# A quantised feed-forward stage behind an mLSTM layer: whole-tile products, another floor for the largest value, and six of eight transposes of the rounded h moved from TensorE to transposing DMA

## What was changed

Gate and up product of a tile are now two PSUM tensors of 1,024 columns, with one Silu and one multiply each, the gate of the next tile being formed right after the up product of this one. The scale for rounding h is 127 / max(largest |h|, a floor that is known from x), so it no longer waits for the inverse root; that only enters the output scale, which GpSimd forms for two tiles at a time. For tiles 0 to 5, a transposing DMA on SyncE's queue turns the rounded 128x1024 float16 h from SBUF to SBUF. Nothing takes the 1536 off there: the down product gets a ninth matmul, of -1536 with the column sums of w3, which are formed once. w3 is held in float16. Tiles 6 and 7 are transposed on TensorE as before. The down product stands three tiles behind, and there are fewer of the keep-warm matmuls, whose results nobody reads.

```diff
-LAG = 4
+LAG = 3
 Y_BANK = (7, 5)
-TLAG = 3
+TLAG = 2
...
-        bank = [ctx.enter_context(nc.psum_tensor(f"bank{i}", [P, 512], F32)) for i in range(8)]
+        wide = [ctx.enter_context(nc.psum_tensor(f"wide{i}", [P, 1024], F32)) for i in range(2)]
+        bank = [wide[i // 2][:, i % 2 * 512:(i % 2 + 1) * 512] for i in range(4)]
+        bank += [ctx.enter_context(nc.psum_tensor(f"bank{i}", [P, 512], F32)) for i in range(4, 8)]
         bank16 = [b[:, :].bitcast(F16) for b in bank]
...
-        w3q = sb("w3q", [P, JF, E], BF16)
+        w3q = sb("w3q", [P, JF, E], F16)
...
-        sil = D
+        sil = sb("sil", [P, 2, FF])
...
+        hqT = sb("hqT", [P, 2, FF], F16)
+        ones = sb("ones", [P, P], F16)
+        minus_round = sb("minus_round", [GROUP, P], F16)
+        w3sum = sb("w3sum", [GROUP, E], F16)
...
+            def turn_h(t):
+                sp.wait_ge(s["hq_ready"], t + 1)
+                if t >= 2:
+                    sp.wait_ge(s["down_done"], t - 1)
+                sp.dma_start_transpose(hqT[:, t % 2, :].rearrange("p (k c) -> p k c", c=P), hq[:, t % 2, :]
+                                       ).then_inc(s[("turned_even", "turned_odd")[t % 2]], 16)
+            for t in range(TILES + LAG):
+                if t < TILES - 2:
+                    turn_h(t)
+                if t >= LAG:
+                    store(t - LAG)
...
-            def inverse_rms(t):
-                pool.wait_ge(s["ss_ready"], t + 1)
-                pool.wait_ge(s["c_ready"], group_of(t) + 1)
-                link(g.tensor_scalar(fs[:, 1, t:t + 1], fs[:, 0, t:t + 1], ts[:, 9, t:t + 1], RMS_EPS,
-                                     ALU.mult, ALU.add))
-                link(g.tensor_tensor(fs[:, 2, t:t + 1], fs[:, 1, t:t + 1], nhalf[:, 0:1], ALU.pow))
-                g.tensor_tensor(fs[:, 3, t:t + 1], fs[:, 2, t:t + 1], ts[:, 8, t:t + 1], ALU.mult
-                                ).then_inc(s["rn_ready"], 1)
+            def output_scales(p):
+                c = slice(2 * p, 2 * p + 2)
+                pool.wait_ge(s["ss_ready"], 2 * p + 2)
+                pool.wait_ge(s["qs_ready"], 2 * p + 2)
+                link(g.tensor_tensor(fs[:, 1, c], fs[:, 0, c], ts[:, 9, c], ALU.mult))
+                link(g.tensor_scalar(fs[:, 2, c], fs[:, 1, c], 1.0, RMS_EPS, ALU.mult, ALU.add))
+                link(g.tensor_tensor(fs[:, 1, c], fs[:, 2, c], nhalf[:, 0:2], ALU.pow))
+                link(g.tensor_tensor(fs[:, 2, c], fs[:, 1, c], ts[:, 8, c], ALU.mult))
+                link(g.tensor_tensor(fs[:, 1, c], fs[:, 2, c], fs[:, 4, c], ALU.mult))
+                g.tensor_scalar(ts[:, 10, c], fs[:, 1, c], Q_EPS, wm3[:, 0:1], ALU.max, ALU.mult).then_inc(s["os_ready"], 1)
 
             def quantise_h(t):
                 pool.wait_ge(s["qs_ready"], t + 1)
                 if t >= 2:
-                    pool.wait_ge(s["hT_ready"], t - 1)
+                    pool.wait_ge(s[("turned_even", "turned_odd")[t % 2]], 16 * (t // 2))
                 g.tensor_scalar(hq[:, t % 2, :], hb[:, t % 4, :], fs[:, 6, t:t + 1], ROUND16, ALU.mult, ALU.add
                                 ).then_inc(s["hq_ready"], 1)
-            def scale_out(t):
-                pool.wait_ge(s["clip_ready"], t + 1)
-                pool.wait_ge(s["wmean_ready"], 3)
-                g.tensor_scalar(ts[:, 10, t:t + 1], fs[:, 5, t:t + 1], wmean[:, 2:3], 1.0 / QMAX, ALU.mult, ALU.mult
-                                ).then_inc(s["os_ready"], 1)
 
...
+            pool.wait_ge(s["wmean_ready"], 3)
+            link(g.tensor_scalar(wm3[:, :], wmean[:, 2:3], 1.0 / QMAX, 0.0, ALU.mult, ALU.add))
             for i in range(TILES + LAG):
-                if i < TILES:
-                    inverse_rms(i)
-                if 1 <= i < TILES - 1:
-                    quantise_h(i - 1)
-                    scale_out(i - 1)
-                if i == TILES - 1:
-                    scale_out(i - 1)
-                if i == TILES:
-                    scale_out(i - 1)
-                if i == 0:
-                    scales_of_x(1)
-                if i == 1:
-                    inverse_root(2)
                 if i == 2:
                     quantise_x(range(HALF + 2, TILES))
                     scales_of_x(2)
+                if i % 2 == 0 and 2 <= i <= TILES:
+                    output_scales(i // 2 - 1)
+                if i < TILES - 2:
+                    quantise_h(i)
+                if i == 0:
+                    scales_of_x(1)
+                    inverse_root(2)
...
+            def gate_silu(i):
+                act.wait_ge(s["sx_ready"], group_of(i) + 1)
+                act.wait_ge(s["gate_done"], i + 1)
+                if i >= 2:
+                    act.wait_ge(s["h_ready"], i - 1)
+                a.activation(sil[:, i % 2, :], wide[0][:, :], ACT.Silu, scale=ts[:, 7, i:i + 1]
+                             ).then_inc(s["sil_ready"], 1)
...
+            gate_silu(0)
             for i in range(TILES + LAG):
-                if i < TILES:
-                    act.wait_ge(s["sx_ready"], group_of(i) + 1)
-                    for f in range(2):
-                        act.wait_ge(s["up_done"], 2 * i + f + 1)
-                        a.activation(sil[:, f, :], bank[2 * f][:, :], ACT.Silu, scale=ts[:, 7, i:i + 1]
-                                     ).then_inc(s["sil_ready"], 1)
-                t = i - TLAG
-                if 0 <= t < TILES and t % 2 == 0:
-                    act.wait_ge(s["hT_ready"], t + 1)
-                    if t >= 2:
-                        act.wait_ge(s["down_done"], t - 1)
-                    a.activation(hqT[:, t % 2, :], bank16[(4, 6)[t % 2]], ACT.Copy, bias=-ROUND16
-                                 ).then_inc(s["hqT_even"], 1)
                 if i == 1:
                     evacuate_xT()
+                if i + 1 < TILES:
+                    gate_silu(i + 1)
+                if i == 1:
+                    centre_x(2)
                 if i == 2:
-                    centre_x(2)
+                    quantise_x(range(HALF, HALF + 2))
+                if i == 2:
+                    act.wait_ge(s["w3sum_laid"], 1)
+                    a.activation(w3sum[:, :], bank[6][0:GROUP, 0:E], ACT.Copy).then_inc(s["w3sum_ready"], 1)
+                if i == TILES:
+                    evacuate_hT(i - TLAG)
+                if i == TILES - 1:
+                    quantise_h(i - 1)
                 if i < TILES:
-                    act.wait_ge(s["h_ready"], 2 * i + 2)
-                    if i:
-                        act.wait_ge(s["ss_ready"], i)
-                    a.activation(hsq, hb[:, i % 4, :], ACT.Square, accum_out=fs[:, 0, i:i + 1]
-                                 ).then_inc(s["ss_ready"], 1)
+                    square_h(i)
                 if i == 0:
                     lay_weights(2, 0)
                     lay_weights(2, 1)
-                if i == 2:
-                    quantise_x(range(HALF, HALF + 2))
-                if i == TILES - 1:
-                    act.wait_ge(s["qs_ready"], i)
-                    act.wait_ge(s["hT_ready"], i - 2)
-                    a.activation(hq[:, (i - 1) % 2, :], hb[:, (i - 1) % 4, :], ACT.Copy, scale=fs[:, 6, i - 1:i],
-                                 bias=ROUND16).then_inc(s["act_hq_ready"], 1)
-                t = i - LAG
-                if 0 <= t < TILES - 2:
-                    act.wait_ge(s["down_done"], t + 1)
-                    act.wait_ge(s["os_ready"], t + 1)
-                    if t >= 2:
-                        act.wait_ge(s["out_ready"], t - 1)
-                    a.activation(otmp[:, t % 2, :], bank[Y_BANK[t % 2]][:, 0:E], ACT.Copy, scale=ts[:, 10, t:t + 1]
-                                 ).then_inc(s["o_scaled"], 1)
+                if LAG <= i < TILES + LAG - 2:
+                    scale_output(i - LAG)
...
+                dve.wait_ge(s["wscale_ready"], 2)
+                link(v.tensor_scalar(ts[:, 13, ht], invx[:, ht], wscale[:, 1:2], Q_EPS * RMS_EPS ** 0.5 * QMAX,
+                                     ALU.mult, ALU.mult))
...
-            def clip_maximum(t):
-                dve.wait_ge(s["rn_ready"], t + 1)
-                v.tensor_scalar(fs[:, 5, t:t + 1], fs[:, 4, t:t + 1], fs[:, 3, t:t + 1], Q_EPS,
-                                ALU.mult, ALU.max).then_inc(s["clip_ready"], 1)
-            def scales(t):
-                dve.wait_ge(s["clip_ready"], t + 1)
-                link(v.reciprocal(fs[:, 7, t:t + 1], fs[:, 5, t:t + 1]))
-                v.tensor_scalar(fs[:, 6, t:t + 1], fs[:, 7, t:t + 1], fs[:, 3, t:t + 1], QMAX,
-                                ALU.mult, ALU.mult).then_inc(s["qs_ready"], 1)
+            def scale_of_h(t):
+                link(v.tensor_reduce(fs[:, 4, t:t + 1], hb[:, t % 4, :], X, ALU.max, apply_absolute_value=True))
+                link(v.tensor_scalar(fs[:, 5, t:t + 1], fs[:, 4, t:t + 1], ts[:, 13, t:t + 1], 1.0 / QMAX,
+                                     ALU.max, ALU.mult))
```

(194 more changed lines are left out.)

## What the kernel has to compute

```python
def mlstm(q, k, v, Wi, bi, Wf, bf, ln_scale):     # 16 sequences of 64, 16 heads of 16
    log_D = log_fg + ig                              # gates of q, k, v; causal
    D = exp(log_D - max_log_D);  C = (qh @ kh.T) / sqrt(dh) * D
    h = (C / (normalizer + EPS)) @ vh                # then normalised per head, times ln_scale
def rmsnorm(x): return x * rsqrt(mean(x * x, -1) + 1e-6)
def activation_quant(x):
    scale = 127.0 / clip(max(abs(x), -1), 1e-5, None)
    return clip(round(x * scale), -128, 127) / scale
def weight_quant(w):
    scale = 1.0 / clip(mean(abs(w)), 1e-5, None)
    return clip(round(w * scale), -1, 1) / scale
def bitlinear(x, w): return activation_quant(rmsnorm(x)) @ weight_quant(w).T
def ffn(x):                                          # w1, w2: 1024x256, w3: 256x1024
    h = silu(bitlinear(x, w1)) * bitlinear(x, w2)
    return bitlinear(h, w3)
x = x + mlstm(layernorm(x), ctx, ctx, ...)           # x: 16 x 64 x 256, f32
x = x + ffn(layernorm(x))
```

## The kernel as it stood

| | before |
|---|---|
| median of 3 runs | 104.71 us (103.81 to 105.97) |
| the profiled execution: time, span | 104.14 us, 102.4 us |
| PE busy | 85.7 us (84%) |
| DVE busy | 76.8 us (75%) |
| ACT busy | 71.1 us (69%) |
| POOL busy | 71.9 us (70%) |
| chain that ended last, by engine | POOL 33%, DVE 30%, PE 17%, issue 7%, DMA 5%, ACT 4% |

### One profiled run, no edit

How to read it: one execution, slowest core, us unless ns; L and a number is a source line. 1 busy time by engine, 2 the same in 40 slices (tenths; PEclk the granted TensorE clock), 3 DMA queues, 4 the chain that set the end, 5 groups by cost and what they waited for, 6 DMA issues and landing times.

```text
span 102.4 us, 3227 instructions
## 1 busy us (share of the span) xinstructions
PE 85.7 (84%) x1263; PEld 51.2 (50%) x1263; DVE 76.8 (75%) x200; ACT 71.1 (69%) x136; POOL 71.9 (70%) x131
## 2 busy tenths in 40 slices
PE   5995997999999999998379999797069989969920
PEld 2333964635696687667333344342043766547610
DVE  1067799898588766796899998999395797999620
ACT  0403696996969888985878696695656699699400
POOL 7920018989999899969989974087844478988710
PEclk9999999999999999999965599999985999999999
DMA  4899992179710000000000000000000001011250
GB/s 26 288 363 356 399 403 78 24 250 367 253 19 6 3 6 3 6 6 6 0 0 0 0 0 0 0 0 0 3 6 0 0 0 51 0 51 51 68 185 12
DMA packets 6643, 8.43 MB, mean 82 GB/s; under 512 B 1484, under 2 KB 5324, under 8 KB 6628
## 3 DMA queue, kind: packets, MB, share of 16 engines
q1 hardware_dynamic: 6016, 7.80, 21.9%
q10 hardware_dynamic: 612, 0.42, 2.3%
HBM read 6.97 MB, written 1.25 MB: 80 GB/s over the span
## 4 chain that ended last, share of the span: by engine, by line
POOL 33%; DVE 30%; PE 17%; issue 7%; DMA 5%; ACT 4%; POOLq 0%; DVEq 0%; ACTq 0%
PE bank L1279 9%; POOL vbd L315 6%; DMA xs<-x 5%; PE bank L1052 4%; POOL hq L445 3%; DVE kbd L1009 3%; DVE st L744 3%; PE bank L1264 3%; POOL w1f L355 3%; POOL w2f L355 3%; POOL hw L376 2%; DVE q L755 2%; POOL w1f L364 2%; POOL w2f L364 2%; DVE fs L1021 2%
## 5 line engine op out<-in xcount | busy, mean ns | idle before, releaser
L1052 PE MATMUL bank<-warm 128*128 128x512 bf16 x79 | 21.0, 415 | 1.2 <-DVE warm L738 1.2
L1052 PEld LDWEIGHTS bank<-warm 128*128 128x128 bf16 x79 | 8.1, 106 | 11.7 <-issue 4.1
L1009 DVE TENSOR_TENSOR kbd<-bank,D 128x512 f32<-128x512 f32 x16 | 10.5, 686 | 4.4 <-ACT D L686 4.3
L939 DVE TENSOR_TENSOR C<-bank,D 128x512 f32<-128x512 f32 x16 | 10.3, 684 | 3.4 <-PE bank L1108 3.1
L1279 PE MATMUL bank<-w1q,xqT 128*128 128x512 bf16 x32 | 11.4, 442 | 1.8 <-ACT xqT L607 0.7
L686 ACT ACTIVATE D<-bank,ts 128x512 f32<-128x512 f32 x16 | 10.4, 680 | 1.5 <-PE bank L1279 1.2
L1279 PE MATMUL bank<-w2q,xqT 128*128 128x512 bf16 x32 | 11.2, 437 | 0.0
L1171 PE MATMUL bank<-vbd,C 128*64 128x34 f32 x256 | 9.2, 226 | 1.9 <-DVE C L939 1.9
L620 ACT ACTIVATE D<-bank 128x512 f32<-128x512 f32 x16 | 9.3, 592 | 2.1 <-PE bank L1129 1.8
L704 ACT ACTIVATE sq<-kbd 128x1024 f32<-128x1024 f32 x8 | 8.4, 1053 | 2.4 <-DVE kbd L1009 2.4
L1171 PEld LDWEIGHTS bank<-vbd,C 128*64 128x64 f32 x256 | 8.2, 137 | 3.3 <-DVE C L939 2.7
(11 more groups left out here) (134 smaller groups left out, 200.3 us busy)
## 6 DMA issues: line engine op xcount, KB each, us to landing
xs<-x SPq DMA_DIRECT2D x2, 512.0 KB, 6.4
kT<-ctxT SPq DMA_DIRECT2D x2, 512.0 KB, 7.5
vs<-vpair SPq DMA_DIRECT2D x2, 512.0 KB, 8.9
w1f<-w1T SPq DMA_DIRECT2D x1, 1024.0 KB, 12.2
w2f<-w2T SPq DMA_DIRECT2D x1, 1024.0 KB, 5.0
w3f<-w3T SPq DMA_DIRECT2D x1, 1024.0 KB, 8.0
out<-C SPq DMA_DIRECT2D x8, 128.0 KB, 1.7
gd<-gparts SPq DMA_DIRECT2D x2, 96.0 KB, 3.2
```

The source lines that it names most:

```text
L939: v.tensor_tensor(C[:, c % 2, :], bank[2 + c % 2][:, :], D[:, c % 3, :], ALU.mult).then_inc(s["C_ready"], 1)
L1009: v.tensor_tensor(hb[:, i % 4, f * 512:(f + 1) * 512], bank[2 * f + 1][:, :], sil[:, f, :], ALU.mult).then_inc(s["h_ready"], 1)
L1052: mm(bank[b][:, :], warm[:, 0:P], warm[:, :], start=True, stop=True)
```

## Expected

The prediction took a rotation, no one engine, to bound the feed-forward stage, with waits over GpSimd. 3.8 us from the pace and 1.5 us at tile 7's rounding made 104.7 - 5.3, about 99.4 us, range 96 to 107.

## Timing with the edit

The edit saved 4.4% of the run time.

The changed kernel takes 99.16 us (median of four runs, 98.96 to 100.3) against 104.26 us before in the same measurement: a ratio of 0.956, with a 95% interval of 0.947 to 0.965. Its profiled execution took 99.08 us, its span 97.3 us. Executions of a kernel fall into a faster and a slower state; every ratio in this text compares those of the faster state alone, so it need not be the quotient of the two medians beside it.

A forecast was written before the change was run, and what follows sets the result against it.

The forecast's parts named there:

- What bounded the steady part: Feed-forward stage: a rotation, no one engine, 3.52 us a tile, with waits over GpSimd's inverse root, rounding and residual.
- The new pace: Steady tiles: VectorE keeps multiply, reduction and about 0.4 us of small operations; 3.0 to 3.1 us a tile.
- What the pace saves: From tile 3's h to tile 7's: 16.1 us for four tiles, of which 3.8 us go.
- The last tile: From tile 7's h to its rounding: 3.0 us in place of 4.5 without the inverse root, so 1.5 us go.
- The start of the stage: Start of the feed-forward stage, where tiles 1 to 3 wait for x: gains little.
- the fewer keep-warm matmuls: Keep-warm matmuls: having fewer of them could also cost clock; no size given.
- The turn by DMA: Transposing DMA of 256 KB, the new wait: a turn bounded at 3 to 6 us.
- one chance in four to 10 us or more: Slow DMA turn, 10 us or more: some 5.5 us a tile, end near 108 us; chance one in four.
- Hidden, about 6 us of slack: Down product stands two tiles behind rounding, about 6 us, so the DMA turn is hidden.

## Afterwards

### Why the prediction was right

Forecast were 99.4 us (96 to 107) and "faster by over 2%" with a chance of 0.64; measured were 99.16 us, a ratio of 0.956 (0.947 to 0.965). **The main cause is that ScalarE now takes the gate's Silu one tile ahead.** Moving that Silu alone back behind the square and the output scaling, with wide products and DMA turns kept, gave 102.87 us (ratio to the kernel before 1.002, 0.998 to 1.006): the whole gain gone, and 15.90 in place of 11.77 us from tile 3's h to tile 7's. That is what the order is worth in the changed kernel. The reverse, this Silu taken ahead in the kernel before with all else kept, was not tried, and by the estimate below it would have met GpSimd's own work at about 3.4 us a tile.

**What bounded the steady part: half right.** The prediction read a rotation of 3.52 us a tile in which no engine is full, and put it down to GpSimd's chain (inverse root, rounding, residual), which the chain of waits shows. The kernel before with the scale freed of the inverse root kept a pace of 3.54 us in its last tiles and took 104.72 us, a ratio of 1.015 (0.995 to 1.036), so that chain was not what bound alone. There was a second loop of the same length: multiply (VectorE), square, output scaling, Silu (ScalarE), multiply. It can be read in ScalarE's timeline of the kernel before, beside VectorE's multiplies at 86.68 and 90.20 us:

```profile
88.01 1.06 ACT L704 ACTIVATE sq<-kbd 128x1024 f32<-128x1024 f32 x1 [0.85 <-DVE kbd L1009]
88.97 0.19 ACT L704 ACTIVATION_READ_ACCUMULATOR sq<-kbd 128x1 f32 x1
89.06 0.46 ACT L723 ACTIVATE C<-bank,ts 128x256 f32<-128x256 f32 x1
89.42 1.25 ACT L686 ACTIVATE D<-bank,ts 128x512 f32<-128x512 f32 x2
```

ScalarE waits 0.85 us for the multiply before its square, and the next multiply starts when the first half of Silu is out. "No engine is full" holds for the average of two tiles only: the copies of the transposed h alternate, and ScalarE, with its copy, is busy 3.51 of 3.51 us from 83.17 to 86.68 us, VectorE, with its own, 3.45 of 3.52 us from there to 90.20. The copies alone don't make the pace, though: put back into the changed kernel, with Silu ahead, they gave 3.19 us.

GpSimd's timeline of the kernel before, one tile:

```profile
85.75 0.26 POOL L435 TENSOR_SCALAR fs<-fs,ts 128x1 f32<-128x1 f32 x1
...
88.44 0.73 POOL L459 TENSOR_TENSOR C<-C,x 128x256 f32<-128x256 f32 x1
89.27 0.26 POOL L435 TENSOR_SCALAR fs<-fs,ts 128x1 f32<-128x1 f32 x1
```

Each tile of it begins 0.1 us after ScalarE has read out the sum of squares (85.65 and 89.16 us), so GpSimd was fed at this pace. But from one tile's last instruction to the next one's first only 0.1 us is left, so its own work is an estimated 3.4 us a tile. The 2.94 us of the changed kernel therefore need the lighter scale too; how the gain divides between it and the order on ScalarE was not measured.

**The new pace: right.** Expected were 3.0 to 3.1 us a tile from VectorE's own work. Measured: 2.94 us, without idle time. What each part is worth comes from undoing it: Silu's place 3.98 us a tile against 2.94; the transposes on TensorE, with their copies on VectorE and ScalarE, 3.19; Silu and multiply in halves 3.00. Taking the transposes back costs 1.7 us of span (99.0 against 97.3).

**What the pace saves: the sum was read too simply.** The prediction took the 16.06 us from tile 3's h to tile 7's as four tiles at one pace and let 3.8 us go; 4.3 went (11.77 us after). But four tiles at 3.52 us are 14.1 us. The pace saves four times 0.58, 2.3 us. The other 2.0 us were lost between tiles 3 and 5 of the kernel before, for the greater part because the products of tile 4 began at a granted clock of 0.50 and took 3.4 us in place of 1.9. After, that stretch falls ahead of tile 3.

**The last tile: right in size.** Tile 7's rounding was to come 3.0 us after its product in place of 4.5; it came 2.96 us after. The scale without the inverse root brings two thirds of this (with it alone the distance was 3.52 us), the rest is the copy of a transposed h that VectorE no longer makes in between (with the transposes back on TensorE it was 3.45 us). Not all of it reaches the end: from there to the last output product scaled 4.51 us pass in place of 3.78, and the last but one scaling waits 0.81 us for GpSimd's output scales.

**The start of the stage: mis-sized.** "Gains little" was 1.30 us lost (tile 3's h at 75.44 in place of 74.14 us). The column sums of w3, eight matmuls that turning by DMA calls for, ran ahead of tile 3's up product at the lower clock, 1.91 us. Formed one tile earlier, off this path, they took 1.04 us, and tile 3's h began at 74.07. Where they stood at the same place and the granted clock stayed at 1.00 (the run with Silu and multiply in halves), tile 3's h began at 74.06. So it takes both, the sums and the low clock, and the clock did not come out the same in every run. Whether the fewer keep-warm matmuls, of which the prediction said that they could cost clock, have a part in this was not tested; over the whole program the mean granted clock is 0.947 after and 0.950 before.

**The sum came out partly by luck.** Of the 5.1 us between the spans, -1.3 are at the start, +4.3 over the tiles, +1.5 at the rounding, -0.7 from there to the last scaling, and +1.3 from that to the end. The last term has no part in the forecast: in the profiled execution of the kernel before one of the eight stores landed after 3.6 us, where the median is 1.7, and SyncE waited 3.0 us at the end in place of 1.4 in every other profile. Without it, an estimate, the profile of before would be 1.6 us shorter and the gain about 3.5 us. Whether the executions without a profile had such a store is not known.

**The turn by DMA: inside the bound.** 3 to 6 us were allowed, 3.1 measured. The prediction gave one chance in four to 10 us or more. The Trainium skill, "VectorE: DVE Perf Modes", section on the three transpose paths, gives 1309 ns for a 128x128 block by DMA, from which the prediction had an estimated 10.5 us for eight. The trace doesn't bear that sum out: eight blocks turned by one instruction landed in 3.1 us, so they do not follow one another at that price. "Hidden, about 6 us of slack" was right for the pace and too generous for the end: with every turn doing its work twice the pace stayed at 2.94 to 2.98 us, but the rounding of tile 7 waited 1.55 us for its buffer and the kernel took 101.05 us. The slack there is about 1.0 us. How a turn of 10 us would end was not tried.

### What to carry to other kernels

When every engine idles a little and the pace is longer than each one's work, follow one engine's own timeline around one period, noting which of its instructions wait for the current tile and which could serve the next; put the latter first. An in-order engine that takes tile i's square before tile i+1's Silu closes a loop, and the pace is then the sum of its members. Several chains of the same length can stand side by side, as here; the chain of waits shows one of them, and easing one alone brings nothing. When a saving is read off a stretch of tiles, check that they all ran at one pace and one clock. And look at what a new trick (here the column sums) puts on the one place where the path is still bare.

### What the runs showed of the hardware

A turn of 256 KB from SBUF to SBUF held SyncE 1.24 us at issue and landed after 3.1 us; with a second one issued 1.27 us behind each, turns landed 3.1 to 3.3 us after their own issue. In the windows view of after, ahead in the loads (11 to 14 us) and around one turn (70 to 72 us), the last two columns are the busy share of the DMA engines and GB/s:

```profile
11.00:14.00 3.00, 3.00 (x81) 2.65 (x74) 2.39 (x11) 2.23 (x6) 0.00 (x0) 1.00 1.05 403
```
```profile
70.00:72.00 2.00, 0.67 (x8) 0.70 (x9) 1.93 (x4) 0.92 (x3) 1.59 (x5) 0.85 0.68 131
```

Loads moved about 384 GB/s per full share (403 / 1.05), the turn about 193 (131 / 0.68): half. The Trainium skill, "Advanced Engine Details and Errata", section "X-Bar Transpose (TRN2)", says that transposing DMAs are as fast as regular ones. This measurement differs, but it sets a turn within SBUF against loads from memory; a plain copy of 256 KB within SBUF was not run.

The rounding of tile 7 on VectorE, 128x1024 from float32 to float16 within SBUF, took 1.17 us after, where GpSimd's add had begun 0.11 us before it; GpSimd's small multiply of 128x2, begun while the rounding still ran, took 0.65 in place of 0.20 us. Timeline of after, GpSimd:

```profile
86.58 0.20 POOL L461 TENSOR_TENSOR fs<-fs,ts 128x2 f32<-128x2 f32 x1
...
90.06 0.72 POOL L479 TENSOR_TENSOR C<-C,x 128x256 f32<-128x256 f32 x1 [0.57 <-ACT C L731]
90.74 0.65 POOL L461 TENSOR_TENSOR fs<-fs,ts 128x2 f32<-128x2 f32 x1
```

With every turn done twice, VectorE began first, at 92.06 us; its rounding took 0.75 us and GpSimd's add, begun 0.29 us later, 1.05 in place of 0.72:

```profile
92.35 1.05 POOL L482 TENSOR_TENSOR C<-C,x 128x256 f32<-128x256 f32 x1 [2.28 <-DMA out<-C]
```

In these rows the one that begins second is the slower; what they share was not tested. The Trainium skill, "GPSIMD Engine Reference", section "1. Specifications", says that GpSimd shares its SBUF interfaces with VectorE and contends with some of that engine's instructions. The rows fit that.
